# Splitting queries and keys into bf16 parts on VectorE instead of GpSimd

**Trace summary.** How to read it: one execution, slowest core, us unless ns; L and a number is a source line. 1 busy time by engine, 2 the same in 40 slices (tenths; PEclk the granted TensorE clock), 3 DMA queues, 4 the chain that set the end, 5 groups by cost and what they waited for, 6 DMA issues and landing times. The chain is left out here.

```text
span 2737.4 us, 38388 instructions
## 1 busy us (share of the span) xinstructions
PE 2453.6 (90%) x14146; PEld 1565.4 (57%) x14146; DVE 1450.5 (53%) x3627; ACT 949.7 (35%) x1650; POOL 872.9 (32%) x909
## 2 busy tenths in 40 slices
PE   6999998579999994589999999999987758999998
PEld 3444444356676662346666666666654655666675
DVE  5899999522222217267766777766761452222221
ACT  4666666200101101225544555445543540110100
POOL 2577777701111110412324323233210261111111
PEclk9999999689999997779999999999998559999999
DMA  9010010133323215466576666665630831323321
GB/s 274 16 39 33 33 46 32 55 125 105 125 96 127 100 60 158 79 116 111 103 115 109 124 109 103 115 112 110 105 52 25 305 134 68 132 93 105 115 94 51
DMA packets 224166, 274.23 MB, mean 100 GB/s; under 512 B 20679, under 2 KB 203717, under 8 KB 224018
## 3 DMA queue, kind: packets, MB, share of 16 engines
q1 hardware_dynamic: 206790, 236.21, 35.8%
q0 software_dynamic: 12592, 33.26, 3.3%
q10 hardware_dynamic: 4636, 2.79, 0.4%
HBM read 180.04 MB, written 92.67 MB: 100 GB/s over the span
## 5 line engine op out<-in xcount | busy, mean ns | idle before, releaser
L1950 DVE TENSOR_REDUCE b_mneg<-b_p_s 128x1 f32<-128x512 f32 (+3 forms) x1024 | 416.5, 483 | 58.2 <-PE b_p_s L2122 58.2
L1824 ACT ACTIVATE b_pt<-b_p_t 128x512 f32<-128x512 f32 (+1 forms) x512 | 339.9, 703 | 259.4 <-PE b_p_t L2134 259.4
L2121 PE MATMUL b_p_s<-b_ks,b_qs 96*128 96x512 bf16 (+3 forms) x1024 | 239.4, 308 | 25.5 <-DMA b_ks<-parts 23.5
L2133 PE MATMUL b_p_t<-b_qs,b_ks 99*128 99x512 bf16 (+3 forms) x1024 | 232.4, 301 | 8.0 <-ACT b_pt L1824 7.3
L1008 PE MATMUL m_p_h<-m_xeT,m_w 128*128 128x512 f32 x512 | 224.6, 597 | 4.5 <-DMA m_w<-in_L_ffn_w 4.5
L1459 PE MATMUL n_p_y<-n_w,n_hT 128*128 128x256 f32 x1024 | 225.0, 380 | 1.6 <-issue 0.8
L1017 PE MATMUL m_p_y<-m_w,m_hT 128*128 128x256 f32 x1024 | 225.0, 380 | 1.5 <-issue 0.8
L1450 PE MATMUL n_p_h<-n_xeT,n_w 128*128 128x512 f32 x512 | 224.0, 595 | 0.9 <-DVE n_xeT L1344 0.9
L1459 PEld LDWEIGHTS n_p_y<-n_w,n_hT 128*128 128x128 f32 x1024 | 193.2, 190 | 30.9 <-issue 5.3
L1017 PEld LDWEIGHTS m_p_y<-m_w,m_hT 128*128 128x128 f32 x1024 | 193.2, 190 | 30.9 <-issue 5.3
L1169 POOL DMA_INDIRECT out_x<-n_ye,n_dest x64 | 63.0, 984 | 409.5 <-DVE n_ye L1359 402.8
(11 more groups left out here) (385 smaller groups left out, 4432.0 us busy)
## 6 DMA issues: line engine op xcount, KB each, us to landing
m_w<-in_L_ffn_w SPq DMA_DIRECT2D x32, 1024.0 KB, 8.5
n_w<-in_L_ffn_w SPq DMA_DIRECT2D x32, 1024.0 KB, 8.4
parts<-b_qp SPq DMA_DIRECT2D x16, 1536.0 KB, 6.0
b_qs<-parts SPq DMA_DIRECT2D x192, 128.0 KB, 4.7
b_ks<-parts SPq DMA_DIRECT2D x192, 128.0 KB, 7.3
rows<-a_zero SPq DMA_DIRECT2D x16, 520.0 KB, 10.9
m_xe<-rows SPq DMA_DIRECT2D x16, 520.0 KB, 3.5
n_xe<-rows SPq DMA_DIRECT2D x16, 520.0 KB, 3.6
```

Of the source, the lines that this page charges most:

```text
L1824: nc.scalar.activation(pt[:, g, lo:hi], p_t[:, :, :].rearrange("p a n -> p (a n)")[:, lo:hi], ACT.Exp).then_inc(exp_ev, 1)
L1950: red = lambda i, src: V.tensor_reduce(to(i), src, AX.X, ALU.max, negate=True)
L2121: mm(p_s[:, m, lo:hi], query(i), keys(i), start=True, stop=False, skip_group_check=True)
L2133: mm(p_t[:, bank, lo:lo + SEQ - j * P], key(j), queries(j), start=True, stop=False, skip_group_check=True)
```

**Timings so far.**

- time, median of three: 2733.76 us
- profiled execution, its own time: 2739.1 us
- its span: 2737.4 us
- granted TensorE clock, mean: 0.936
- TensorE busy: 2453.6 us, 90%
- VectorE busy: 1450.5 us, 53%
- ScalarE busy: 949.7 us, 35%
- GpSimd busy: 872.9 us, 32%
- one subtraction of the split on GpSimd (L1722, 16 of them): 4076 ns
- TensorE (L2121) waiting for keys from `parts`, all of the span: 23.5 us

**Computes.**

```python
Q = (x @ wq.T + bq).reshape(b, l, h, hd).transpose(0, 2, 1, 3)   # 16 heads of 16
K = (x @ wk.T + bk).reshape(b, l, h, hd).transpose(0, 2, 1, 3)
V = (x @ wv.T + bv).reshape(b, l, h, hd).transpose(0, 2, 1, 3)
scores = jnp.einsum('bhqd,bhkd->bhqk', Q, K) / scale
scores = jnp.where(causal[None, None], jnp.asarray(-1000000000.0, x.dtype), scores)
...
scores = scores * head_gates[:, :, None, None]
attn = jax.nn.softmax(scores, axis=-1)
out = jnp.einsum('bhqk,bhkd->bhqd', attn, V)
return out.transpose(0, 2, 1, 3).reshape(b, l, d) @ wo.T + bo
```

**Patch.** The three subtractions leave GpSimd's step, where they stood between the values' bias and the copies of value groups. They go to VectorE's step, behind the four exits of the values and ahead of the residual rows. The instructions, their operands and the semaphores are the same.

```diff
@@ GpSimd, step
                     pool.tensor_tensor(va[:, 1 - par, :, :, 0:HD], vw[:, :, :].rearrange("p t (h c) -> p t h c", c=HD),
                                        bvb[:, :].rearrange("p (h c) -> p h c", c=HD).unsqueeze(1).to_broadcast([P, BT, HEADS, HD]), ALU.add).then_inc(va_ok, 1)
-                if proj:
-
-                    pool.wait_ge(qk_hi, k + 1)
-                    ch.then(pool.tensor_tensor(flat(qp[:, 1, :, :]), flat(qf[:, :, :]), flat(qp[:, 0, :, :]), ALU.subtract))
-                    ch.then(pool.tensor_tensor(flat(qf[:, :, :]), flat(qf[:, :, :]), flat(qp[:, 0, :, :]), ALU.subtract))
-                    pool.tensor_tensor(flat(qp[:, 2, :, :]), flat(qf[:, :, :]), flat(qp[:, 1, :, :]), ALU.subtract).then_inc(q_parts, 1)
                 if t:
                     for j in range(HG):
@@ VectorE, step
                     for i in range(BT):
                         dve.wait_ge(v_ps, BT * k + i + 1)
                         V.tensor_copy(vw[:, i, :], p_p[:, i % 2, 0:D]).then_inc(v_ev, 1)
+                    dve.wait_ge(qk_hi, k + 1)
+                    ch.then(V.tensor_tensor(flat(qp[:, 1, :, :]), flat(qf[:, :, :]), flat(qp[:, 0, :, :]), ALU.subtract))
+                    ch.then(V.tensor_tensor(flat(qf[:, :, :]), flat(qf[:, :, :]), flat(qp[:, 0, :, :]), ALU.subtract))
+                    V.tensor_tensor(flat(qp[:, 2, :, :]), flat(qf[:, :, :]), flat(qp[:, 1, :, :]), ALU.subtract).then_inc(q_parts, 1)
                 if fin:
                     dve.wait_ge(xr_in, 16 * (k - 2))
                     for i in range(BT):
```

**Forecast.** TensorE, nearly without a gap, was taken to set the middle steps' order. 27 us there, plus 3 in step 2, minus 4.4 at the start gave about +26 us: 2759.5 us, 8 times in 10 between 2746 and 2770.

**Effect.** Change in run time: +0.88%.

| | before | after |
|---|---|---|
| time, median of five runs | 2734.95 us | 2757.52 us |
| lowest and highest | 2733.25, 2736.55 us | 2753.15, 2767.65 us |
| profiled execution, its own time | 2739.1 us | 2753.15 us |
| its span | 2737.4 us | 2751.4 us |
| granted TensorE clock, mean | 0.936 | 0.941 |

The kernel became slower: ratio 1.0088, 95% interval 1.0066 to 1.011. The split left GpSimd (186 us less busy) and cost VectorE 109 us. Here is the same stretch of a middle step after the change, in the timeline (start us, us, engine, line, tiles, idle before); it answers to the earlier trace rows.

What follows compares the result with a forecast made beforehand.

Steps and rivals of the forecast that it cites:

- The price of a subtraction: On VectorE, about 1.04 ns an element: 2.29 us for 2048 elements, 6.9 to 7.0 us for three with gaps.
- The case in which operands of mixed f32 and bf16 run twice as fast: VectorE: about 1.15 us each, all three fit the 4.70 us hole, time 2727 us; faster by over 0.2%: 4%.
- The wait in each middle step: Steps 3 to 15: TensorE's third output tile waits for the first residual row, 2.1 us a step, 27 us in all.
- Nothing behind it gives it back: Middle steps: the new wait of 2.1 us is not recovered later, so all 13 count, 27 us.
- Step 2, forecast 3 us slower: Second attention's step 2, without residual rows: the maxima start some 3 us later, adding 3 us.
- off the path: Middle steps: GpSimd's split starts at 1497.19 and releases a transfer whose loads wait for the step's heads anyway.
- The start, forecast 4.4 us earlier: Second attention's start: batch 0's split ends near 1134.0, not 1138.3; loads TensorE waits for come some 4.4 us earlier.
- The sum: Whole kernel: 27 + 3 - 4.4, about +26 us, or 2759.5 us.

**Why the prediction was right, and where its terms were off.**

A middle step is one of steps 3 to 15 of the second attention, in which all four kinds of work go on; the residual rows are VectorE's four additions that empty the output tiles out of TensorE's two buffers.

**The main cause.** The kernel went from 2734.95 to 2757.52 us (ratio 1.0088, 1.0066 to 1.011) because VectorE now does 6.9 us of subtractions in a hole of 4.70 us ahead of the residual rows, and TensorE, whose two output buffers are full, waits for the first of those rows: 1.67 us in each of thirteen middle steps, where it did not wait before. A middle step went from 57.27 to 59.20 us, and 13 x 1.93 = 25.1 us.

What shows that it is the place and not the load: with the third subtraction put back on GpSimd the two on VectorE fit the hole, a middle step takes 57.27 us and the kernel 2730.21 us. With all three behind the residual rows, the same load, a step takes 64.9 us and the kernel 2831.33 us. With a fourth subtraction TensorE's wait grows by 2.33 us, the length of one, to 4.00 us. With the write of the parts held back to about its old place the kernel takes 2757.78 us, so the transfers are not the cause.

**The price of a subtraction: right.** It was forecast at 2.29 us from two other VectorE operations, and took 2.28 to 2.29 us. The case in which operands of mixed f32 and bf16 run twice as fast, so that all three fit the hole, did not come: 2281 ns with a bf16 result and 2292 ns with an f32 one. The Trainium skill, "VectorE: DVE Perf Modes", section "The perf-mode tier table", gives `tensor_tensor` on f32 in SBUF the single rate, 2293 ns for 2048 elements. The trace agrees, and shows the same time for the mixed operands.

**The wait in each middle step: right.** The forecast had the third output tile start 2.1 us later, as it waits for a residual row behind the split. It starts 1.83 us later, 1.67 us of it as a wait, and the step is 1.93 us longer.

**Nothing behind it gives it back: right within the steps.** The loop over the heads takes 33.67 us before and after, and every middle step carries the whole 1.93 us. In step 16, which projects no batch and has no split, 1.7 us came back: TensorE waited 2.9 us before the change and 1.2 us after, both times because the residual rows themselves came late from device memory.

**Step 2, forecast 3 us slower: wrong.** It went from 57.97 to 57.22 us. The forecast had its row maxima start 3 us later, behind the split. They start 0.8 us later after the projections, as VectorE had stood idle for 4.79 us before them, and TensorE then waits 1.26 us for one of them. In return a wait of 1.73 us is gone: GpSimd is free for the first copy of a value group, which stood behind its own split before and for which TensorE's first weighted sums waited. Before the change:

```profile
1221.42 4.07 POOL L1724 TENSOR_TENSOR b_qp<-b_qf,b_qp 128x2048 bf16<-128x2048 f32 x1
...
1225.43 0.43 POOL L1729 COPY b_vg<-b_va 128x272 f32<-128x272 f32 x1
...
1226.07 2.36 PE L2149 MATMUL b_p_p<-b_pt,b_vg 128*32 128x512 f32 x32 [1.73 <-issue]
```

and after it:

```profile
1220.31 0.39 PE L2119 MATMUL b_p_s<-b_ks,b_qs 96*128 96x512 bf16 x1 [1.26 <-DVE b_mneg L1948]
...
1225.03 2.36 PE L2147 MATMUL b_p_p<-b_pt,b_vg 128*32 128x512 f32 x32 [0.18 <-ACT b_pt L1818]
```

The forecast said that GpSimd's split was off the path; that holds for the middle steps and not for step 2. The two waits differ by only 0.5 us, and the clock had a part in the rest: the granted clock of the step was 0.95 before and 0.97 after. With the write of the parts held back GpSimd was as free, and step 2 took 59.2 us at a clock of 0.94. So the gain of step 2 is that of one pair of executions.

**The start, forecast 4.4 us earlier: mis-sized.** The first batch's split was to end 4.4 us earlier on the idle VectorE, and everything behind it too. It ended 1.9 us earlier and the first maxima came 0.6 us earlier. The step that failed priced the split at its undisturbed length, while GpSimd, idle at that moment, began the bias of the values and its sums beside it: 2.28 + 4.33 + 2.75 = 9.4 us instead of 6.9 us. The Trainium skill, "SBUF — State Buffer", section "Who interferes with whom", says that a VectorE instruction with two SBUF inputs contends with a GpSimd instruction that reads SBUF; they share a pair of ports, which one of them has for its whole instruction while the other stands. The trace agrees: GpSimd's 4.23 us span VectorE's first subtraction to its end at 1129.31 and then 2.2 us of its own, and VectorE's second, begun at 1129.35, ends 2.15 us after GpSimd's. The other 1.3 us were lost behind the split, in the loads of the stacked parts, which moved about 133 GB/s where they moved 141 GB/s before. Holding back the second batch's write did not bring it back, and its cause is open.

**The sum.** The forecast was 27 + 3 - 4.4 us. Step 2 came out 3.8 us below its term and the start 3.8 us above its own, so that two errors cancelled: that the total came within 2 us (2759.5 us forecast, 2757.52 us measured) is in part luck. The largest term, 27 us for the middle steps, was right in its mechanism and near in size. Until the last maxima the profiled execution is 22.3 us behind (2075.5 against 2053.2 us): 25.1 - 1.0 from the first three steps - 1.7 in step 16. The medians differ by 22.6 us. The profiled execution as a whole is only 14.0 us longer than that of before, as the part behind the last maxima took 675.9 us and not 684.2 us. In it the code is the same and the granted clock was higher; windows of that part, before and then after:

```profile
2053.00:2738.00 685.00, 600.78 (x2509) 419.64 (x2501) 194.12 (x591) 143.08 (x230) 132.49 (x141) 0.88 0.32 112
```

```profile
2075.50:2751.00 675.50, 587.46 (x2509) 409.26 (x2497) 193.49 (x590) 143.06 (x230) 132.61 (x141) 0.90 0.33 114
```

The other four kernels have the same code there too, and their traces show 680.0, 679.8 and 676.7 us at a granted clock of 0.89, and 676.1 us at 0.90. So this part varies between executions by as much as 8 us whatever the kernel, and it was not forecast. It goes with the clock, and I read it as the reason why the changed kernel's five runs spread over 14.5 us (2753.15 us at a mean clock of 0.941, 2767.65 us at 0.934). That reading rests on the clocks alone and was not tested. Why the kernel with two subtractions on VectorE is some 4.6 us faster than the one before was not isolated either. In its trace step 2 is 2.5 us shorter (55.49 against 57.97 us), where TensorE waits neither for the first copy of a value group nor for the maxima, and the stretch from the maxima of step 15 to the last maxima is 2.4 us shorter, where TensorE waits 0.6 us and not 2.9 us for the late residual rows.

**What to carry to other kernels.**

Before work is moved to an engine with idle time, compare the length of the work with the length of the single hole it goes into, up to the first result that the bottleneck engine needs next: 4.6 us in a hole of 4.70 us cost nothing here, 6.9 us cost the excess in every step, and the same work behind that result cost 5.56 us of wait, 7.6 us a step with what the clock added. Look also at what the relieved engine will now start at the same time, and whether it shares anything with the new one. A wait of the bottleneck can cost more than its length, once TensorE's clock falls with it: here a wait of 4.00 us cost 2.2 us more, one of 1.67 us did not.

**What was not expected of the hardware.**

- A wait of TensorE of 1.67 us in each step left its granted clock at 1.00 in the middle steps (its higher level, 2.4 GHz). A wait of 4.00 us brought it down to its lower level, 1.2 GHz, for part of each step (0.95 to 0.97 on average): the output tile behind the wait took 2.07 us, not 1.13 us, and each step lost about 2.2 us on top of the wait. With a wait of 5.56 us the middle steps had 0.94. The Trainium skill, "TensorE: Matmul & The Clock Gate", section "What's actually happening", describes a gate that halves the clock when TensorE has been idle; the trace agrees.
- Two subtractions of 2048 f32 elements, 2.29 us each alone, took 4.33 and 2.75 us on VectorE beside GpSimd's additions, and a GpSimd addition of 2.34 us took 4.23 us. In the middle steps GpSimd had finished its addition before, and all were undisturbed.
- The loads of the stacked parts at the start moved 133 to 141 GB/s with the DMA engines busy over 90% of the time, while the write of the same parts, in pieces of about 1 KB as well, moved 347 GB/s.
